# A graph attention layer's first stage: adjacency and projection by turns, an 8-bit adjacency, degrees computed later

**Trace summary.** How to read it: one execution, slowest core, us unless ns; L and a number is a source line. 1 busy time by engine, 2 the same in 40 slices (tenths; PEclk the granted TensorE clock), 3 DMA queues, 4 the chain that set the end, 5 groups by cost and what they waited for, 6 DMA issues and landing times. The chain is left out here.

```text
span 2328.7 us, 39446 instructions
## 1 busy us (share of the span) xinstructions
PE 1987.6 (85%) x16165; PEld 1741.8 (75%) x16165; DVE 1286.3 (55%) x1627; ACT 1053.9 (45%) x1050; POOL 488.1 (21%) x338
## 2 busy tenths in 40 slices
PE   4594999999987609999946889845999999999998
PEld 4584999999986309999944778624888888888887
DVE  2556899999847616777759412253343343343342
ACT  4217899888802305555512013124353453453441
POOL 3271332222202050000036420047011010010111
PEclk9996999999998859999977999977999999999999
DMA  7607411111302066677746532046353443452433
GB/s 272 261 0 279 167 39 38 38 39 39 25 13 84 1 243 220 240 250 251 260 169 217 157 107 69 31 153 151 118 144 97 123 131 95 127 148 90 131 77 127
DMA packets 143087, 303.94 MB, mean 131 GB/s; under 512 B 15868, under 2 KB 39548, under 8 KB 138801
## 3 DMA queue, kind: packets, MB, share of 16 engines
q1 hardware_dynamic: 128704, 270.07, 34.7%
q0 software_dynamic: 14272, 32.28, 5.3%
HBM read 236.10 MB, written 74.91 MB: 134 GB/s over the span
## 5 line engine op out<-in xcount | busy, mean ns | idle before, releaser
L694 PE MATMUL attn_acc<-attn_vals,attn_mask 128*128 128x198 bf16 (+1 forms) x4096 | 474.4, 229 | 35.2 <-DVE attn_mask L635 26.0
L694 PEld LDWEIGHTS attn_acc<-attn_vals,attn_mask 128*128 128x128 fp8e4 x4096 | 393.0, 98 | 37.1 <-issue 33.7
L593 ACT ACTIVATE attn_mask<-attn_s_row,gat_big_s 128x2048 fp8e4<-128x2048 f32 x208 | 395.0, 1988 | 57.0 <-PE attn_acc L696 43.1
L696 PE MATMUL attn_acc<-attn_vals,gat_adj 128*128 128x99 bf16 x2048 | 283.4, 208 | 0.0
L1693 DVE TENSOR_TENSOR moe_w_lo<-moe_raw,moe_w_hi 128x2048 fp32r<-128x2048 f32 x64 | 146.8, 2293 | 234.1 <-ACT moe_w_hi L1650 234.1
L1650 ACT CAST moe_w_hi<-moe_raw 128x2048 fp32r<-128x2048 f32 x64 | 122.1, 1908 | 222.5 <-PE moe_y_ps L1618 191.7
L696 PE MATMUL attn_acc<-attn_vals,attn_below 128*128 128x99 bf16 x2048 | 202.2, 210 | 0.0
L323 PE MATMUL moe_h_ps<-moe_x_hi,moe_w_hi 128*128 128x512 f32 x512 | 200.0, 391 | 1.6 <-DVE moe_x_lo L1698 1.6
L324 PE MATMUL moe_h_ps<-moe_x_lo,moe_w_hi 128*128 128x512 f32 x512 | 199.7, 390 | 0.0
L325 PE MATMUL moe_h_ps<-moe_x_hi,moe_w_lo 128*128 128x512 f32 x512 | 199.7, 390 | 0.0
L696 PEld LDWEIGHTS attn_acc<-attn_vals,gat_adj 128*128 128x128 fp8e4 x2048 | 196.3, 96 | 0.0
(11 more groups left out here) (286 smaller groups left out, 4383.1 us busy)
## 6 DMA issues: line engine op xcount, KB each, us to landing
moe_raw<-in_L_ffn_W_dram SPq DMA_DIRECT2D x64, 1024.0 KB, 5.1
moe_wg<-in_L_ffn_w_gate_dram SPq DMA_DIRECT2D x23, 768.0 KB, 6.0
moe_wu<-in_L_ffn_w_up_dram SPq DMA_DIRECT2D x23, 768.0 KB, 7.7
moe_wd<-in_L_ffn_w_down_dram SPq DMA_DIRECT2D x23, 768.0 KB, 9.1
adj_a<-in_adj_dram SPq DMA_DIRECT2D x16, 1024.0 KB, 4.9
attn_s_row<-s_rows SPq DMA_DIRECT2D x16, 1024.0 KB, 4.8
sym_a<-in_adj_dram SPq DMA_DIRECT2D x32, 512.0 KB, 4.7
sent<-all_zeros SPq DMA_DIRECT2D x1, 11776.0 KB
```

The costliest lines, as they stand in the source:

```text
L593: act.activation(mask[u][:, j, :], s1_row[:, u, :], ACT.Sigmoid, bias=big_s2[:, j, h:h + 1], scale=BIG, saturate=False).then_inc(stepped, 1)
L694: mm = pe.matmul(o[:, 0:first], mask[u][:, j, cols], both[:, 0:first], start=(j == 0 and b % 2 == 0), stop=(j == NT - 1), skip_group_check ...
L696: mm = pe.matmul(o[:, 3 * C1:6 * C1], second, both[:, 3 * C1:6 * C1], start=False, stop=(j == NT - 1), skip_group_check=True)
```

**Old kernel.**

| | us |
|---|---|
| median of three runs | 2327.65 (2326.54 to 2328.87) |
| the profiled execution, its own time | 2330.49 |
| its span in the trace | 2328.7 |
| adjacency loads, casts and transpositions | 0 to 70 |
| statistics | 70 to 86 |
| projection, 8-bit mask | 86 to 178 |
| factors, first masks, until PE's first product of the attention | 178 to 206 |
| attention, until DVE's last reduction begins | 206 to 691 |
| the rest: output, experts, diffusion, experts | 691 to 2329 |

**Task.**

```python
seq = (x @ W_seq).reshape(N, H, DH)                  # x after layer norm, H = 16, DH = 32
score1 = jnp.einsum('nhd,d->hn', seq, a1)
score2 = jnp.einsum('nhd,d->hn', seq, a2)
scores = leaky_relu(score1[:, :, None] + score2[:, None, :], 0.2)
scores = scores + (1.0 - adj)[None, :, :] * MASK_VAL # -65500
attn = softmax(scores, axis=-1)
hidden = einsum('hij,jhd->ihd', attn, seq)
...
adj = (A + A.T) * 0.5 + eye                          # third block
deg = sum(adj, axis=1); dinv = deg ** -0.5
y = Coefficient2 @ (dinv[:, None] * adj * dinv[None, :]) @ x   # Coefficient2 is adj
```

**Change tried.** The four blocks `transpose_adj`, `norm_stats`, `project_heads` and `softmax_factors` become one, `front`. An order written out by `front_order` says in which turn PE, ACT and DVE take the items: P is the projection of one tile, A the transposition of one tile of adj, T the turning of four tiles of s1, I the row of isolated nodes for four tiles, M the two steps of the largest score. It reads A0 A1 P0 P1 A2 P2 A3 P3 I0 P4 T0 A4 P5 A5 P6 P7 A6 T1 P8 A7 P9 I1 P10 A8 P11 A9 T2 P12 P13 A10 P14 A11 P15 I2 A12 T3 A13 M0 A14 M1 A15 I3.

- W_seq, a1, a2 and the first x tiles are loaded ahead of adj, which has three buffers. DVE and POOL share the products with a1 and a2. The weight stands in two halves of 272 columns (256 of `seq`, 16 of the scores), so a tile is 24 products of 272 columns.
- adj is cast with the sign turned (-1), transposed in two PSUM halves of eight squares, and DVE copies each half straight to 8 bits (`raw`, in the memory of the second mask buffer). The isolated rows come from a product with ones on PE (`misc`), and DVE joins them by OR on four tiles' columns at a time (`fill`). The 12 and 4 subtractions that made `adj8` on POOL and DVE and the row through DRAM go.
- The largest score goes through PE (transposition, reduction on DVE, product with ones) in place of POOL.
- SP writes s1 in four parts, loads the rows of heads 0 and 1 within `front`, and writes the 8-bit adjacency (four transfers of 1 MB) behind the last copy, ahead of the zero fill. POOL prepares head 0's values at the end of `front`.
- In `attention`, head 0 has six tiles by `is_gt` and ten by sigmoid, its AND goes tile by tile and PE waits tile by tile; head 1 waits for the transfers that read `raw`.
- `graph_product` reads the 8-bit negative transpose (subtract in place of add, a copy with scale -1), and computes the degrees at its start.

```diff
+def front_order():
+
+    order, held, a = [("A", 0), ("A", 1)], [], 2
+
+    def put(item, then=()):
+        order.append(item)
+        order.extend(held)
+        held[:] = then
+    for p in range(NT):
+        put(("P", p), [("T", p // 4)] if p % 4 == 3 else [])
+        if p % 3 != 0 and a < NT - 4:
+            put(("A", a), [("I", a // 4)] if a % 4 == 3 else [])
+            a += 1
+    for n in range(NT - 4, NT):
+        put(("A", n), [("M", n - NT + 4)] if n < NT - 2 else [])
+    return order + [("I", 3)]
...
+def front(nc, k, adj, x, W_seq, a1, a2, seq, rowsum, colsum, mean, rstd, bn, adj8, mask, s1_row, vals, s1, s2,
...
+        raw = mask[1]
...
+        def a_tile(t):
+            return a_spare if t % 3 == 0 else s1_row[:, t % 3 - 1, :]
...
+                for q in range(4):
+                    sp.wait_ge(row_kept, q + 1)
+                    sp.dma_start(s1_rows[:, 512 * q:512 * q + 512], s1T[:, 512 * q:512 * q + 512]).then_inc(wrote, 16)
+                sp.wait_ge(wrote, 64)
                 for u in range(2):
+                    sp.wait_ge(cast, NT - 2 + u)
+                    sp.dma_start(s1_row[:, u, :], s1_rows[u:u + 1, :].to_broadcast([P, N])).then_inc(rows_in[u], 16)
+                sp.wait_ge(evacuated, 2 * NT)
                 for q in range(4):
+                    sp.dma_start(adjT_dram[512 * q:512 * q + 512, :].rearrange("(t p) n -> p t n", p=P),
+                                 raw[:, 4 * q:4 * q + 4, :]).then_inc(spilled[q], 16)
 
...
+                pool.wait_ge(copied, 2 * NT)
+                pool.memset(seq[:, :, :, DH:C1], 1.0).then_inc(pool_ready, 1)
+                pool.wait_ge(pool_ready, 2)
+                pool.wait_ge(summed, 2 * NT)
+                pool.wait_ge(exps, 2)
+                prepare(Chain(pool, ch_p), seq, ea, eb, vals, 0, 0)
...
+                    act.activation(ab[:, t % 2, :], a_tile(t), ACT.Copy, scale=-1.0,
+                                   accum_out=rowsum[:, t:t + 1]).then_inc(cast, 1)
...
+                def keep(p):
+                    for f in range(2):
+                        act.wait_ge(summed, 2 * p + f + 1)
+                        act.copy((s1, s2)[f][:, p, :], out[f][:, D // 2:HC]).then_inc(scored, 1)
+                        act.copy(seq[:, p, 8 * f:8 * f + 8, 0:DH], out[f][:, 0:D // 2].rearrange("p (h d) -> p h d", d=DH)
+                                 ).then_inc(copied, 1)
...
+                        act.activation(iso8[:, 512 * i:512 * i + 512], misc[:], ACT.Copy, scale=-1.0,
+                                       saturate=False).then_inc(iso_kept, 1)
...
+                def evacuate(t):
+                    for f in range(2):
+                        dve.wait_ge(turned, 2 * t + f + 1)
+                        dve.tensor_copy(raw[:, 8 * f:8 * f + 8, t * P:(t + 1) * P], turned_ps[f][:],
+                                        saturate=False).then_inc(evacuated, 1)
+
+                def fill(q):
+                    dve.wait_ge(iso_kept, q + 1)
+                    dve.wait_ge(evacuated, 8 * q + 8)
+                    words = slice(q * P, (q + 1) * P)
+                    dve.tensor_tensor(adj8[:].bitcast(I32)[:, :, words], raw[:].bitcast(I32)[:, :, words],
+                                      iso8.bitcast(I32)[:, words].rearrange("p (a n) -> p a n", a=1).to_broadcast([P, NT, P]),
+                                      ALU.bitwise_or).then_inc(adj_done, 1)
...
+                dve.wait_ge(w_high, 1)
+                dve.tensor_tensor(w_lo[:], w, w_hi[:], ALU.subtract).then_inc(w_split, 1)
+                low_part(0)
+                for what, i in ORDER[2:]:
+                    if what == "P":
+                        if i + 1 < NT:
+                            low_part(i + 1)
+                        if i % 4 == 0 and i + 4 < NT:
+                            variances(i // 4 + 1)
+                        if i % 4 == 1 and i + 3 < NT:
+                            scales(i // 4 + 1)
+                        if i + 2 < NT:
+                            norm(i + 2)
...
+                    elif what == "A":
+                        if i % 4 == 3:
+                            isolate(i // 4)
+                        evacuate(i)
+                        if i == 7 or i == 11 or i == NT - 2:
+                            fill(i // 4 - 1)
...
+                def project(p):
+                    if p + 1 < NT:
+                        turn(p + 1)
+                    pe.wait_ge(low, p + 1)
+                    for f in range(2):
+                        if p:
+                            pe.wait_ge(copied, 2 * p + f - 1)
+                            pe.wait_ge(scored, 2 * p + f - 1)
+                        three_pass(pe, out[f][:], [(hi[p % 2][:, j, :], lo[p % 2][:, j, :], w_hi[:, j, f, :], w_lo[:, j, f, :])
+                                                   for j in range(KD)]).then_inc(summed, 1)
+
+                def adjacency(t):
                     pe.wait_ge(cast, t + 1)
+                    for f in range(2):
+                        if t:
+                            pe.wait_ge(evacuated, 2 * t + f - 1)
+                        for j in range(NT // 2):
+                            mm = pe.transpose(turned_ps[f][:, j, :], ab[:, t % 2, (8 * f + j) * P:(8 * f + j + 1) * P], k.identb[:])
+                        mm.then_inc(turned, 1)
                     for j in range(NT):
+                        mm = pe.matmul(col_ps[:, j:j + 1], ab[:, t % 2, j * P:(j + 1) * P], k.ones[:, 0:1], start=False,
                                        stop=False, skip_group_check=True)
+                    mm.then_inc(ab_used, 1)
...
-    COMPARED = (7, 11, 15)
+    COMPARED = [(2, 5, 7, 10, 13, 15)] + [(7, 11, 15)] * (H - 1)
...
+        elif h == 1:
+            eng.wait_ge(spilled[j // 4], 16)
...
+                def first_masks():
+                    dve.wait_ge(rows_in[0], 16)
+                    for q in range(NQ):
+                        for j in range(4 * q, 4 * q + 4):
+                            if j in COMPARED[0]:
+                                compare(0, j)
+                        for j in range(4 * q, 4 * q + 4):
+                            apply(0, j, 1)
+                        if q in SPLIT:
+                            flip(0, q)
...
-        at = c.sb("at", [P, R, HW], BF16)
+        at = c.sb("at", [P, R, HW], FP8)
...
-                    eng.tensor_tensor(s[j % R][:], a[:, j % R, :], at[:, j % R, :], ALU.add).then_inc(built, 1)
+                    eng.tensor_tensor(s[j % R][:], a[:, j % R, :], at[:, j % R, :], ALU.subtract).then_inc(built, 1)
                 else:
-                    eng.copy(s[j % R][:], at[:, j % R, :]).then_inc(built, 1)
+                    eng.activation(s[j % R][:], at[:, j % R, :], ACT.Copy, scale=-1.0).then_inc(built, 1)
...
-                    ch.link(dve.tensor_scalar(half_dinv[:], dinv[:], 0.5, None, ALU.mult))
+                    ch.link(dve.tensor_tensor(deg[:], rowsum[:], colsum[:], ALU.add))
+                    ch.link(dve.tensor_scalar(deg[:], deg[:], -0.5, 1.0, ALU.mult, ALU.add))
+                    ch.link(dve.tensor_scalar(some[:], deg[:], 0.0, None, ALU.is_gt))
+                    dve.tensor_scalar(deg[:], deg[:], 1e-30, None, ALU.max).then_inc(deg_ready, 1)
+                    dve.wait_ge(deg_ready, 1)
+                    dve.wait_ge(deg_rooted, 1)
+                    newton_rsqrt(ch, dinv[:], root[:], deg[:], t[:])
+                    ch.link(dve.tensor_tensor(dinv[:], dinv[:], some[:], ALU.mult))
+                    dve.tensor_scalar(half_dinv[:], dinv[:], 0.5, None, ALU.mult).then_inc(dinv_ready, 1)
+                    dve.wait_ge(dinv_ready, 1)
...
-    adjT_dram = nc.dram_tensor("adjT_dram", [N, N], BF16, kind="Internal").ap()
+    adjT_dram = nc.dram_tensor("adjT_dram", [N, N], FP8, kind="Internal").ap()
```

622 lines of the change are left out of this document (310 added, 312 removed).

**Estimate beforehand.** The row of head 2, behind the adjacency spill and zero fill, was taken to hold the attention's end. Landing at 33 + 101 + 68 = 202 against 254.96, 53 us sooner, it gave 2327.65 - 53 = 2275 us; range 2260 to 2302.

**After the run.** Change in run time: -2.2%.

The changed kernel takes 2276.78 us (median of four runs, 2276.13 to 2278.72), 0.9778 of the kernel before (95% interval 0.9761 to 0.9795): 51.7 us less by the ratio. Run once more beside the experiments it took 2274.92 us, 0.9752 (0.9736 to 0.9768). The forecast was 2275. A ratio compares the fast executions of two kernels on the same chip; one per cent is 23.3 us.

| | before | after | difference |
|---|---|---|---|
| until PE's first product of the attention | 205.75 | 138.16 | -67.6 |
| from there to DVE's last reduction | 485.5 | 503.1 | +17.6 |
| from there to the end | 1637.5 | 1635.5 | -2.0 |

What follows compares the result with a forecast made beforehand.

Steps and rivals of the forecast that it cites:

- S = 134: Front: the last copy of the turned adjacency ends at 134 us, 101 us of DVE work and waits after 33.
- 436.2 us: Attention: time from the arrival of head 2's row to DVE's last reduction, taken to stay as before.
- three signs of being wrong: Row far from its forecast 68 us after the last copy; attention after it longer than 436 us; PE late in the front.
- S + 68: Head 2's row lands 68 us after the last adjacency copy (2 to issue, 62.4 of transfers, 4 more): at 202 us.
- The rule "the gain is how much sooner the row lands": Attention: head 2's row holds the end, so its landing at 202 against 254.96 gives the whole gain, 53 us.
- the second rival: Attention: the row does not hold the end and PE's own path decides, 67 us sooner, 2260 us; chance 0.07.
- P0 at 33: Start of the front: loads, weight products, statistics, half copies and the weight's low part let the first projection start at 33 us.
- The copy at 1.2 us: Front: DVE's copy of 1024 elements from PSUM to 8 bits takes 1.2 us, no faster mode.
- the rival with 0.64: Front: the 8-bit copy is as cheap as the 16-bit one, 0.64 us, last copy at 122, time 2263; chance 0.10.
- PE waits here: Front, from first projection to last copy: PE's sum of 76 us lies under DVE's 101, so PE waits for DVE.
- PE's price: Front: 1.4 us of PE per adjacency tile at full speed (ends 1.15 and 2.3), 76 us for the stretch.
- The rival of the lower clock: Front: PE stays at the lower clock throughout, 144 us of PE work, last copy at 177, time 2317; chance 0.11.

Runs made afterwards that it cites:

- the two runs: Head 0's comparison tiles put back from six to three: on the changed kernel 2274.17 us (0.9759); on it with the zero fill in two parts 2265.00 us (0.9709).
- the second kernel without turns: Changed kernel with all sixteen adjacency tiles ahead of the first projection, plus the zero fill in two parts behind the rows of heads 3 and 5: 2280.54 us, 0.9785.

**Why the prediction was right, point by point.**

**The total.** 2275 against 2276.78. That it came so close is luck in part, since four errors of up to 6.8 us cancelled, each read in the spans: the last copy 6.2 us sooner than forecast (127.78 for S = 134), the row 70.5 us behind it in place of 68, the attention behind the row 443.0 us in place of 436.2, the end 2.0 shorter: -6.2 + 2.4 + 6.8 - 2.0 = +1.0. Of the three signs of being wrong that the prediction named, two came: the attention behind the row took longer than 436 us, and PE is the late one in much of the front. The third did not: the row landed 2.4 us from S + 68.

**The rule "the gain is how much sooner the row lands"** held for the kernel after and failed for the one before. The row came 56.7 us sooner and the last reduction 50.0. That the row held the end before, by 6 us, was the wrong size: the kernel before gained 1.9 us with the row of head 2 out of the way. I had taken the 6 us as what was left after PE's own path; PE's waits around the row are 4.26 of it, and the gap in its instructions near 606 (1.25 and 0.35) had nothing to do with the row. After the change the row costs 12 to 14 us, about the distance from the forecast to the second rival's 2260, which the prediction worked out and rightly put aside. So the rule rests on the row holding the end by more than a little: the sum took 53 us as the gain because it counted from the old row, though the old end hardly hung on it.

**P0 at 33** was right: the low part of the weight ends at 32.29. POOL's second set of products ended at 25.4 and not at 20, without harm.

**The copy at 1.2 us** was right, 1.217, and the rival with 0.64 falls: 16 bits out would have been 0.684, as the run shows. The Trainium skill, "VectorE: DVE Perf Modes", section "What auto-detection actually checks", agrees with both: the faster mode for the output of 16 bits alone.

**S = 134 by DVE's 77 and 24 of waits** failed in its reason, and by 6 us in its size. From 32.3 to 127.8 are 95.5 us, of which DVE is busy some 73 and waits some 22.6: both terms are near the forecast, but the reason for the waits is another. DVE is not the one late engine: until 70 and from 89 to 115 PE is (36.73 of 38, 6.00 of 6, 19.63 of 20), and DVE waits for it, 11.6 us for high parts (before all but some 2 us of these, what came last was the turn in PE's list) and 9.9 for transpositions. Only from 70 to 83, where statistics, isolated rows, copies and an OR follow each other on DVE, and from 115 on, is DVE late. The 24 us of waits that I put on DVE's list were for the most part PE's work under another name. "PE waits here" was the wrong sentence: it set PE's 76 us of work against DVE's 101 of work and waits, where work against work is 82 to 73.

**PE's price** was right: 1.07 + 0.54, less the overlap, 1.3 a tile between the bounds of 1.15 and 2.3, and 82 us in all for 76. The rival of the lower clock did not come: granted 1.00 for most of the front, and the transpositions at 1.07 us. In a small way it did: behind PE's 3.65 us of waiting at 84.87 the clock falls to 0.72. In the order without turns many transpositions do run at the lower pace, but there DVE is late and not PE, so they cost nothing that the runs show. The Trainium skill, "TensorE: Matmul & The Clock Gate", section "HAM oscillation — how this bites in real kernels", describes the slow clock coming back between short bursts of products that wait for a DMA. This case's rows show the like for waits on DVE, in five of the six profiles with the wait at 84, and the sixth, 1.00 behind 3.42 us, does not.

**Spill and zeros**: the queue had no gap, and moved 386 GB/s from 138 to 191, not 395; that and the row's own way make 70.5 us where the forecast had 68. Head 1 didn't wait for the spill. The gain in head 0 was lost in the wait for head 2, as said (some 4 us of it, by the two runs, and not the 6 of the prediction).

**Behind the row**, the fixed 436.2 us became 443.0. The waits of PE behind head 1's end before were short, so that it went on at full clock; now it stands 11.02 us and pays an estimated 2.7 for the clock. The gap of 4.95 us at 556 against 1.6 near 606 is 3.3 more. It differs between executions: 4.0 to 5.7 us in all in ten of the eleven profiles read with the new attention, 0.6 in one, and 1.6 and 3.1 in the two with the old. In both kernels the product behind it comes 12 to 17 us after SP issues the fill of a small table, `tags` (539.50 and 594.61); what causes it, and whether the change makes it longer, stays open. The halves of a head follow each other at 14.73 us in place of 14.68, over 28 halves some 1.3 more.

**The degrees** lay under the wait for y, as said. DVE's own rows at the start of the diffusion, which answer to the earlier trace rows:

```profile
1144.05 0.17 DVE L1538 TENSOR_TENSOR sym_deg<-all_rowsum,all_colsum 128x16 f32<-128x16 f32 x1 [3.71 <-PEq L105]
...
1149.81 0.77 DVE L1230 SCALAR_TENSOR_TENSOR two_x<-sym_y,all_weight,two_x 128x512 f32<-128x512 f32 x1 [2.68 <-DMA sym_y<-back,all_get_from]
```

2.68 us of the 8.50 are left.

**What to carry to other kernels.**

When a stage gets faster, look at once for transfers that were ordered by the old times: here 20 MB of zeros that were nearly free before, ahead of a small row, cost 12 to 14 us after. Add up the busy time of each engine by stretches and not over a stage: two engines that take turns at being late are not sped up by relieving one of them, 15 us off DVE gave some 5. Work put by turns pays where two stages are late on different engines: 19 us here. And check the theory behind a number that came out right: here DVE's list had the forecast's length, for another reason than the forecast's.

**What the runs showed of the hardware.**

A wait of PE for another engine is often followed by a lower granted clock, but not always. In the six profiles of kernels with the changed kernel's own front PE waits 3.4 to 3.7 us near 84, and in the 6 us around it the granted clock is 0.52 to 0.82 in five and 1.00 in one. In the three with a shorter wait there (1.45 us with the OR moved, 2.36 with the cheaper copies, 1.90 with one column sum) it is 1.00.

The granted clock can also read 1.00 where PE's pace per column is that of the lower level: sixteen transpositions took 1.89 us in the earlier trace rows, in a stretch that reads 1.00, and 2.08 us in the second kernel without turns, in 58 us that read 1.00, against 1.07 in the front by turns. So read the pace from the rows of the products, and the granted clock beside it.

DVE's copy of 128x1024 from PSUM takes 1.217 us to 8 bits and 0.684 to 16.
